# Nine chained layers on one core: loads, copies and clears in another order at stage openings, and TensorE products that nobody reads

### What is the reference?

```python
x = x + _L0_xattn_ref(_layernorm(x), ctx_2048, ctx_2048, gamma)   # 8 channels a head, softmax over 256 channels
x = x + _L0_ffn_ref(_layernorm(x), ...)      # down(silu(gate) * up), 704 wide, scaled weights
x = x + _L1_xattn_ref(_layernorm(x), ctx_2048, ...)  # 16 heads of 16, keys from ctx, operands quantised to 8 bits
x = x + _L1_ffn_ref(_layernorm(x), ...)
x = x + _L2_xattn_ref(_layernorm(x), ctx_2048, ..., 64)  # banded attention over channels
x = x + _L2_ffn_ref(_layernorm(x), ...)      # ternary weights, 8 bit activations
x = x + _L3_xattn_ref(_layernorm(x), ctx_2048, ctx_2048)  # sigmoid attention
x = x + _L3_ffn_ref(_layernorm(x), ...)      # 8 experts of 176, top 2, and a shared one

def _L1_ffn_ref(hidden_states, ...):         # 16 heads of 128, 4 experts of 256, top 2
    a = _attention(_layernorm(hidden_states, ln1_w, ln1_b), wq, bq, wk, bk, wv, bv, wo, bo)
    h = hidden_states + a
    m = _moe(_layernorm(h, ln2_w, ln2_b), w_gate, we1, be1, we2, be2)
    return h + m
...
def _moe(h, w_gate, we1, be1, we2, be2):
    ...
    raw = jax.nn.softmax(x @ w_gate, axis=-1)
    top_vals, top_idx = jax.lax.top_k(raw, TOP_K)
    w = jax.nn.softmax(top_vals, axis=-1)
    comb = jnp.zeros((t, E), x.dtype).at[jnp.arange(t)[:, None], top_idx].add(w)
```

### What does the change do?

`Kit.warm` issues `n` bf16 products of 256 columns into a PSUM bank, and nobody reads them. They stand before and behind the ends of stages 0, 2, 3, 4 and 7 (by index in the list), before the first scores of stages 0 and 4, before the attention of stage 2 and before the routing weights are turned. Stage 3 loads its columns first, then its weights in groups of four heads with a semaphore for each group, and engines wait for what they use. In stage 4 ScalarE's square root comes first and it makes q_bias; VectorE no longer does. The selector's copy moves from ScalarE to GpSimd, and the mixture's additions on GpSimd begin after the norm's last tile.

```diff
+    def warm(self, e, bank, n):
+        for _ in range(n):
+            e.matmul(self.bank(bank)[:, 0:D], self.ident_b, self.ones.bitcast(BF16), start=True, stop=True)
...
@@ ChannelAttention.score_products
+        if u == 0:
+            self.kit.warm(e, 5, 40 if self.band is None else 60)
         if j == 0:
             e.wait_ge(self.stack_sem(t), 12 * DMA * (t // N_STACK + 1))
@@ ChannelAttention.tensor
         e.wait_ge(self.kit.load.ident_b, 1)
+        e.wait_ge(self.kit.load.ones, 1)
@@ ChannelAttention.scalar
         e.wait_ge(self.kit.load.ident, DMA)
-        self.clear_keys(e, 0)
-        self.clear_keys(e, 1)
-        self.ln.scalar(e)
         self.begin_scalar(e)
         self.clear_keys(e, 2)
         self.clear_keys(e, 3)
@@ Stage0.begin_scalar
-        pass
+        self.clear_keys(e, 0)
+        self.clear_keys(e, 1)
+        self.ln.scalar(e)
@@ Stage4
     def begin_scalar(self, e):
+        self.ln.scalar(e)
         e.wait_ge(self.s.loaded, self.LOADED)
+        e.activation(self.q_bias, self.cols[:, 0:1], ACT.Copy, scale=HD8 ** -0.5).then_inc(self.s.extra, 1)
         e.copy(self.band, self.band32).then_inc(self.s.extra, 1)
+        self.clear_keys(e, 0)
+        self.clear_keys(e, 1)
     def begin_vector(self, e):
-        e.wait_ge(self.s.loaded, self.LOADED)
-        e.tensor_scalar(self.q_bias, self.cols[:, 0:1], HD8 ** -0.5, None, ALU.mult).then_inc(self.s.extra, 1)
+        pass
@@ Route
     def turn_weights(self, e):
         s, kit = self.s, self.kit
+        kit.warm(e, 7, 18)
         e.wait_ge(s.route, self.SPLIT)
...
+    def gpsimd(self, e):
+        e.wait_ge(self.s.sel_in, DMA)
+        e.tensor_copy(self.selector, self.sel32).then_inc(self.s.selector, 1)
+
     def scalar(self, e):
         s = self.s
-        e.wait_ge(s.sel_in, DMA)
-        e.copy(self.selector, self.sel32).then_inc(s.selector, 1)
         e.wait_ge(s.route, 2)
         e.activation(self.pr, self.pr, ACT.Exp).then_inc(s.route_exp, 1)
@@ WideFFN.gpsimd
-        pass
+        self.route.gpsimd(e)
@@ Stage3Mixture.gpsimd
         x = self.kit.x
+        self.src_normal(e, NT - 1)
+        super().gpsimd(e)
         for t in range(NT):
             e.tensor_tensor(x[:, t, :], x[:, t, :], self.h3[:, t, :], ALU.add).then_inc(self.s.x_done, 1)
@@ Stage2.attend_tensor
         n_steps = len(self.STEPS)
+        self.kit.warm(e, 7, 90)
@@ Stage3
+    def load_four(self, e, group):
+        s, A, cols = self.s, self.kit.A, slice(group * 4 * HD3, (group + 1) * 4 * HD3)
+        sem = (s.four0, s.four1, s.four2, s.four3)[group]
+        for w, n in zip(self.w, ("wq", "wk", "wv")):
+            e.dma_start(w[:, :, cols], A[f"L1_ffn_{n}"].rearrange("(c p) d -> p c d", p=P)[:, :, cols]).then_inc(sem, DMA)
+        e.dma_start(self.bv_row[:, cols], A["L1_ffn_bv"][cols].partition_broadcast(P)).then_inc(sem, DMA)
 
     def sync(self, e):
-        for buf, view in self.loads:
-            e.dma_start(buf, view).then_inc(self.s.w_in, DMA)
+        s, A = self.s, self.kit.A
+        e.dma_start(self.cols, A["w_l3_cols"]).then_inc(s.cols_in, DMA)
+        self.load_four(e, 0)
+        e.dma_start(self.rope, A["c_rope"]).then_inc(s.w_in, DMA)
+        for i in range(2):
+            own = slice(i * S, (i + 1) * S)
+            e.dma_start(self.mask[own], A["c_causal"][own, :, own]).then_inc(s.w_in, DMA)
+        e.dma_start(self.wo, A["L1_ffn_wo"].rearrange("(h p) d -> p h d", p=P)).then_inc(s.out_in, DMA)
+        e.dma_start(self.bo_row, A["L1_ffn_bo"].partition_broadcast(P)).then_inc(s.out_in, DMA)
+        for group in range(1, 4):
+            self.load_four(e, group)
@@ Stage3.tensor
         self.turned.tensor(e, self.y_there)
         e.wait_ge(self.s.copies_a, NBLK * DC)
-        self.wait_weights(e)
@@ Stage3.scalar
         self.ln1.scalar(e)
-        self.wait_weights(e)
+        e.wait_ge(self.s.cols_in, DMA)
         self.turned.scalar(e)
...
+WARM_BEFORE = {0: (3, 36), 2: (3, 10), 3: (5, 28), 4: (0, 30), 7: (0, 12)}
+WARM_BEHIND = {0: 14, 2: 90, 3: 14, 4: 36, 7: 12}
@@ build
                     stage.tensor(e)
                     if n < last:
+                        kit.warm(e, *WARM_BEFORE.get(n, (0, 0)))
                         stage_end(e, kit, n)
+                        kit.warm(e, 7, WARM_BEHIND.get(n, 0))
```

### Where does the old version spend its time?

How to read it: one execution, slowest core, us unless ns; L and a number is a source line. 1 busy time by engine, 2 the same in 40 slices (tenths; PEclk the granted TensorE clock), 3 DMA queues, 4 the chain that set the end, 5 groups by cost and what they waited for, 6 DMA issues and landing times.

```text
span 2931.5 us, 51566 instructions
## 1 busy us (share of the span) xinstructions
PE 2591.4 (88%) x19148; PEld 1554.9 (53%) x19262; DVE 1989.7 (68%) x4322; ACT 1508.9 (51%) x2965; POOL 1188.3 (41%) x1350
## 2 busy tenths in 40 slices
PE   5999898499999999859999999897799965689999
PEld 2555455345455555545666666655566632444557
DVE  8888325799999999955565665546577759753221
ACT  2555312299999999926666666422244445421110
POOL 6220001578888888803232323301677753100000
PEclk9999999899999999979999999898799987889999
DMA  5433100055555666530000000100433310020000
GB/s 125 73 70 63 34 0 20 6 105 111 113 115 113 115 113 116 110 140 1 1 1 1 1 1 1 43 1 9 75 66 64 64 61 1 1 84 1 7 8 15
DMA packets 376537, 150.24 MB, mean 51 GB/s; under 512 B 282688, under 2 KB 370880, under 8 KB 375296
## 3 DMA queue, kind: packets, MB, share of 16 engines
q1 hardware_dynamic: 376288, 146.95, 23.7%
HBM read 58.03 MB, written 15.47 MB: 25 GB/s over the span
## 4 chain that ended last, share of the span: by engine, by line
PE 57%; DVE 21%; ACT 9%; POOL 4%; DMA 3%; issue 3%; SPq 1%; another core or an unknown queue 1%; POOLq 0%; DVEq 0%; ACTq 0%
PE psum L1089 11%; ACT l_probs_i L1683 8%; PE psum L1878 8%; DVE l_mx L1619 8%; PE psum L1110 7%; PE psum L365 5%; PE psum L1921 4%; PE psum L1870 4%; PE psum L345 3%; PE psum L326 3%; DVE l_nmax L409 2%; PE psum L1911 2%; POOL l_probs_t L1776 2%; PE psum L1891 1%; PE psum L329 1%
## 5 line engine op out<-in xcount | busy, mean ns | idle before, releaser
L1619 DVE TENSOR_REDUCE l_mx<-psum 128x1 f32<-128x512 f32 x1024 | 630.6, 678 | 18.9 <-remote 17.9
L1683 ACT ACTIVATE l_probs_i<-psum,l_mx,l_sq 128x1024 uint8<-128x1024 f32 x512 | 611.0, 1199 | 25.4 <-PE psum L1515 24.5
L1776 POOL CAST l_probs_t<-l_probs_x 128x2048 bf16<-128x2048 uint8 x256 | 483.7, 1890 | 40.7 <-DMA l_probs_x<-l_probs_i 27.0
L479 ACT ACTIVATE l_probs<-psum 128x512 f32<-128x512 f32 (+1 forms) x512 | 250.5, 541 | 324.0 <-PE psum L345 324.0
L409 DVE TENSOR_REDUCE l_nmax<-psum 128x2 f32<-128x512 f32 (+1 forms) x512 | 293.8, 615 | 80.1 <-PE psum L329 55.4
L1528 PEld LDWEIGHTS psum<-l_v_nat,l_probs_t 128*128 128x128 bf16 x4096 | 241.2, 97 | 186.4 <-POOL l_probs_t L1776 12.0
L1089 PE MATMUL psum<-l_yT,l_up 128*128 128x512 f32 (+2 forms) x640 | 289.9, 601 | 2.6 <-DMA l_down<-w_l_d 1.8
L2025 ACT ACTIVATE l_swapped<-psum,l_cols 64x512 f32<-64x512 f32 x256 | 174.6, 682 | 207.6 <-PE psum L1878 204.4
L1528 PE MATMUL psum<-l_v_nat,l_probs_t 128*128 128x16 bf16 x4096 | 245.0, 170 | 7.7 <-POOL l_probs_t L1776 7.1
L1964 DVE SCALAR_TENSOR_TENSOR l_by_cos<-psum,l_cols,l_rope 128x512 f32<-128x512 f32 x128 | 96.1, 751 | 221.5 <-ACT l_swapped L2025 182.6
L2085 POOL TENSOR_TENSOR l_q<-l_by_cos,l_swapped 128x512 f32<-128x512 f32 x64 | 81.2, 1268 | 325.9 <-DVE l_swapped L1966 325.9
(11 more groups left out here) (354 smaller groups left out, 4864.8 us busy)
## 6 DMA issues: line engine op xcount, KB each, us to landing
l_q_stack<-l_parts_dram SPq DMA_DIRECT2D x192, 64.0 KB
l_k_stack<-l_parts_dram SPq DMA_DIRECT2D x192, 64.0 KB
l_probs_x<-l_probs_i SPq DMA_TRANSPOSE x256, 2.7
l_parts_dram<-l_parts0q SPq DMA_DIRECT2D x16, 192.0 KB, 2.9
l_parts_dram<-l_parts0k SPq DMA_DIRECT2D x16, 192.0 KB, 2.1
l_parts_dram<-l_parts1q SPq DMA_DIRECT2D x16, 192.0 KB, 4.8
l_parts_dram<-l_parts1k SPq DMA_DIRECT2D x16, 192.0 KB, 3.9
x_res<-x SPq DMA_DIRECT2D x4, 512.0 KB, 5.6
```

What stands on the lines that cost most here:

```text
L479: e.activation(self.probs[m % 6][:, a, :], self.kit.bank(3 + u % 3)[:, 0:2 * w], ACT.Exp).then_inc(s.weights, 1)
L1619: e.tensor_reduce(self.mx[:, n % 4, b:b + 1], self.kit.bank(u % MAX_RING), AX.X, ALU.max).then_inc(s.maximum, 1)
L1683: e.activation(self.probs_i[n % RING][:, half * HALF:(half + 1) * HALF], self.kit.bank(3 + 2 * (u % 2), 2), ACT.Exp, bias=self.mx[:, n % 4 ...
L1776: e.tensor_copy(self.probs_t[n % RING].rearrange("p (c two) n -> p c two n", two=2), pairs).then_inc(s.whole, 1)
```

### What were the times without the change?

| what | value |
|---|---|
| time, median of 3 | 2936.22 us (2930.12 to 2941.35) |
| profiled execution, its own time | 2933.63 us |
| its span | 2931.5 us |
| TensorE busy | 2591.4 us (88%) |
| VectorE, ScalarE, GpSimd busy | 1989.7, 1508.9, 1188.3 us |
| chain that ended last | PE 57%, DVE 21%, ACT 9%, POOL 4%, DMA 3%, issue 3% |
| granted TensorE clock, 1275 to 1305 us (stage 3 opens) | 0.50 |
| granted TensorE clock, 1895 to 1910 us (mixture opens) | 0.50 |
| granted TensorE clock, 2040 to 2075 us (stage 4 opens) | 0.50 |
| granted TensorE clock, 2400 to 2460 us (stage 5 opens) | 0.50 |
| granted TensorE clock, 2610 to 2620 us (stage 7 opens) | 0.54 |
| VectorE L179 x16, the norm's last step, at 1272.45 us in stage 3 | 5.26 us |
| VectorE L965, logits of stage 7 minus their maximum, at 2612.43 us | 0.29 us |
| mean PE clock over the span | 0.949 |

### Faster or slower?

Change in run time: -0.58%.

The changed kernel takes 2918.4 us (median of 6; 2914.0 to 2923.5) against 2935.95 us before (median of 6 in the same comparison). The ratio is 0.9942, with a 95% interval of 0.9925 to 0.9959: faster by 0.6%, some 17 us, where 40 us were forecast.

The account below looks back on a forecast made before the run. Stage openings were taken as the bound, with TensorE idle or at 0.50 of its clock; 14 + 12 + 9 + 7 - 3 + 3 = 42 us, cut to 40 for overlaps, gave 2896 us, range 2878 to 2918.

Parts of the forecast that it names:

- Step 1: Stage 3: copies need only the small column load, run while y arrives; projections start near 1293 at full clock: 14 us gained.
- Step 2: Mixture: GpSimd's additions held back give 4 us, a warm clock for the 64 routing products 8 us: 12 us gained.
- Step 3: Stage 7: Exp no longer waits for selector load and 1.66 us copy; with a warmer clock, 9 us gained.
- The warmer clock: Stage 7: counted together with the selector copy's move to GpSimd in the 9 us gain, without its own size.
- Step 4: Stage 4: ScalarE's first use of a product starts only 2 us sooner, full-clock scores add 5 us: 7 us gained.
- Step 5: Stage 0: 40 products before the first scores take 4 to 8 us, partly won back: 3 us lost.
- won back: Stage 0: part of the 4 to 8 us taken by the 40 products is recovered, leaving minus 3 us.
- Step 6: Stages 1 and 2: 3 us gained, with no row named.
- way to the other side: Products fail to hold the clock, delay ready work in stages 0, 2, 3, 4: 2940 us; chance of slower 0.02.

### Why was the prediction wrong?

**The main cause.** The kernel became 17 us faster, not 40, because its gain comes from the new order of loads, copies and waits; the unread TensorE products, from which almost half of the forecast came, are together worth nothing. Without any of them the changed kernel takes 2908.2 us against 2931.0 before (ratio 0.9924, interval 0.9897 to 0.9951). With them alone, in the old order, it takes 2932.4 us (ratio 1.0005, 0.9990 to 1.0020). That taking them out of the changed kernel gains further is not settled by the times, since the two ratios to the kernel before, 0.9942 (0.9925 to 0.9959) and 0.9924, overlap. What each edit of the new order is worth was not tried by itself; the lengths of the stages without unread products give it: 10.4 us in stage 3, 7.4 us in stage 7, 2.5 us in the mixture and 0.9 us in stage 4.

**Step 1, stage 3: forecast -14 us, measured -11.2.** The forecast read that ScalarE's copies waited for the last of ten loads. That was right: with a semaphore of its own for the small column table the projections start 23.8 us into the stage instead of 35.0, and this difference of 11.2 us is the gain of the stage. The overlap was wrong. The copies were to run while the tiles of y arrive, with the projections 22.7 us into the stage (1293 - 1270.3); in the program ScalarE takes the norm's last square root first, at 1294.27 us, and all eight copies, 5.45 us, come behind it. The full clock was wrong too. 90 unread products kept TensorE at 1.00 until about 1289 us, but then its transposes waited 1.1 to 1.6 us at a time for y, and the clock was at 0.50 from 1290 to 1302 us. Eight projections took 5.23 us, 5.24 before and 5.84 without the 90 products, which start them at the same 23.8 us.

**Step 2, the mixture: forecast -12 us, measured -3.4.** This is the step that missed most. The forecast gave 4 us to the additions held back on GpSimd: VectorE's 16 norm tiles took 5.26 us instead of 10.59, but the routing products started only 2.6 us sooner (11.6 us into the stage, not 14.1). The rest went to a wait that was left in: ScalarE's copies in the mixture still waited for all loads, a pause of 3.33 us for TensorE.

The forecast gave 8 us to a full clock for the 64 routing products; they took 12.30 us, 13.46 before. It assumed that a clock which is up when they begin stays up. The clock was up (1.00 at 1888 to 1890 us) and at 0.50 from 1890 us on. Without any unread product it was up as well when they began, behind transposes that now run without gaps, and they took 11.86 us. Their rows show 128x4 outputs, and with the pause ahead of them closed they still took 11.83 us and the clock fell to 0.50 while TensorE was busy without a gap. With three products of 256 columns put between every four, it stayed at 1.00, and the four took 0.37 us instead of some 0.77 (12.30 us by 16). The Trainium skill, "TensorE: Matmul & The Clock Gate", Part 1 (the HAM clock gate), says that "the default state is throttled, and activity releases the throttle". The trace agrees at the opening of the kernel, where four score products took 1.06 us and behind 40 others 0.60 us; in the mixture a TensorE that is busy in the rows for 2.50 of 2.50 us lost the clock all the same.

**Step 3, stage 7: forecast -9 us, measured -6.7.** The wait was read rightly: the Exp had waited for a load and a 1.66 us copy that it does not need, and now starts 18.3 us into the stage instead of 23.4, 5.1 us sooner. Of these, 1.4 us were lost again, which the forecast put at nothing: the copy that moved to GpSimd ran beside an addition of VectorE, which took 1.68 us, not 0.29. So the products that turn the routing weights start 3.7 us sooner. The warmer clock came in another place than forecast. The 64 routing products took 9.46 us, 8.67 before: with 24 unread products around the stage's start they began at full clock and were at 0.50 for their last 4.7 us, as against 3.2 us before. But TensorE no longer idles 4.97 us ahead of the turned weights, the clock is 1.00 and not 0.50 behind them, and the first eight products for the experts take 3.60 us, not 5.63. This is so without any unread product too (3.60 us, and 329.2 us for the stage), and hardly with them alone (5.16 us, 336.0 us): a shorter wait kept the clock, the filler did not.

**Step 4, stage 4: forecast -7 us, measured -2.6.** Four clears ahead of ScalarE's first use limited the new order, as forecast: that use comes 13.3 us into the stage (2040.42 - 2027.17) instead of 14.7, so some 1.4 us and not 2. Faster scores were to give 5 us; the products gave 1.7 us in one comparison (364.5 without them) and 2.6 in the other (365.4 and 362.8 in the old order). The 60 products ahead of the scores ran for 8.62 us where TensorE waits 7.95 us without them, so the first scores came 31.1 us into the stage, 30.6 us without them, and the clock was at 0.50 again from 2085 to 2090 us.

**Step 5, stage 0: forecast +3 us, measured +8.5.** The sign was right: nothing was being waited for where the 40 products were put. They took 7.04 us, inside the forecast's 4 to 8 us; that range did not follow from its row, by which 40 products at a fourth of 1.06 us each are 10.6 us. What failed is the part "won back". Scores at full clock only made TensorE wait for VectorE's maxima, about 0.6 us each, and the clock was down to 0.50 again from 45 to 60 us. Without these 40 products stage 0 ended at 323.2 us instead of 332.2. Four kernels with them ended it at 329.7 to 332.2, three without at 323.2 to 325.9.

**Step 6, stages 1 and 2: forecast -3 us, measured -2.7.** The forecast named no row for this term, and the agreement is luck. Stage 2 took 803.0 us before, and 795.9, 797.4 and 799.5 to 800.6 in the other kernels, the shortest of them without any unread product. Each of these is one execution, and no effect of the products on the stage was shown.

The forecast's way to the other side, that the products fail to hold the clock and stand ahead of ready work, is in good part what happened to them; it took back what they were to bring and left the gain of the new order.

### What carries over to other kernels?

Before paying for a warm clock, look at what follows: a fast clock is worth something only where TensorE sets the pace, and only if the rows show that it lasts. Removing the wait that let the clock fall did more here than filler in front of it. Filler products ahead of work that is ready cost their own time, here 7 us; compare with a kernel that has all the other edits and no filler. When one semaphore counts all loads of a stage, give the small one that the first copies need its own; here that was worth 11 us. The same wait left in the next stage cost TensorE a pause of 3.3 us, but closing it alone gained nothing, since VectorE's chain, 4 us earlier, ran into GpSimd's additions and waited 4 us there. Ask of every copy moved to another engine what runs beside it.

### What did the runs show of the hardware?

- A TensorE that the profile shows as busy without a gap can lose its clock. This was seen in one execution each of two kernels, one with wide products between the narrow ones and one without. In the mixture with the pause closed, 2.50 us of 2.50 were busy in each stretch, on products of 128x4, and the granted clock went from 1.00 to 0.50. With 0.32 us of 256-column products behind every 0.37 us of them it stayed at 1.00.
- One VectorE operation with two operands in SBUF can wait for a whole run of GpSimd operations, not for one of them: a product of 128x64 took 4.10 us and 4.79 us, and both times ended 0.08 us after the last of GpSimd's additions; without them it takes 0.23 us. In stage 7 an addition of 128x128 took 1.68 us, beside GpSimd's 1.65 us cast, and 0.29 us without. The Trainium skill, "SBUF — State Buffer", section "SBUF: two separate sides", calls the pair of ports that the two engines share "an exclusive lock, not a bandwidth split", held for an instruction. The 1.68 us agree; the 4.10 us, across some six additions of 0.68 us each, are longer than one instruction's hold.
- The granted clock in the rows reads 1.00 from the start of the trace, but four score products took 1.06 us at 31.52 us and 0.60 us behind the 40 products. The record seems to begin with the first change, so the opening of a kernel is judged by the durations.
- The clock stayed up without filler where a wait got shorter: in stage 7 it was 0.50 from 2626 to 2636 us before, behind 4.97 us in which TensorE idled, and 1.00 at the same place (2606 to 2614 us) in the changed kernel without unread products, where it idled 0.58 us.
